# Local attention's layer normalisation, rearranged over three engines in a skewed pipeline

### What is the reference?

```python
def shift_tokens(t):
    a, s = jnp.split(t, 2, -1)
    s = jnp.pad(s, ((0, 0), (1, 0), (0, 0)))[:, :-1]
    return jnp.concatenate([a, s], -1)

def ffn_layer(x, g, bln, W1, b1, W2, b2):
    mu = x.mean(-1, keepdims=True)
    var = ((x - mu) ** 2).mean(-1, keepdims=True)
    xn = (x - mu) / jnp.sqrt(var + 1e-05) * g + bln
    hg = xn @ W1 + b1
    a, gate = jnp.split(hg, 2, -1)
    return a * jax.nn.gelu(gate, approximate=False) @ W2 + b2
```

### Which lines change?

The two passes of four groups become one unrolled sequence over eight. GpSimd makes the shifted copies. VectorE applies the scale and bias right behind its multiplication. On VectorE the centring of group g+3 follows the normalising of group g; on ScalarE the square of g+2 stands between the logarithm and the exponential of g; on TensorE the mean of g+3 follows the variance of g. Four buffers of each kind are used in turn, and waits guard their reuse. The logarithm is written to `rstd` instead of to `sqx`.

```diff
@@ -1495,14 +1495,17 @@
                 if not p and not a:
                     project_out(d, m - 2, u - 2)
 
-            def layer_norm(m, g2):
-
-                for k in range(LN_GROUPS):
-                    pe.wait_ge(sem["shifted"], START + m * LN_GROUPS + k + 1)
-                    pe.matmul(mean_ps[k], R["mean_w"][:, :], xs[:, at_group(g2 * LN_GROUPS + k)], start=True, stop=True).then_inc(sem["mean_done"], 1)
-                for k in range(LN_GROUPS):
-                    pe.wait_ge(sem["sqx_ready"], START + m * LN_GROUPS + k + 1)
-                    pe.matmul(var_ps[k], R["mean_w"][:, :], sqx[:, k, :], start=True, stop=True).then_inc(sem["var_done"], 1)
+            def mean(d, g):
+                pe.wait_ge(sem["shifted"], START + d * NG + g + 1)
+                if g >= 4:
+                    pe.wait_ge(sem["centred"], START + d * NG + g - 3)
+                pe.matmul(mean_ps[g % 4], R["mean_w"][:, :], xs[:, g * GT:(g + 1) * GT], start=True, stop=True).then_inc(sem["mean_done"], 1)
+
+            def variance(d, g):
+                pe.wait_ge(sem["sqx_ready"], START + d * NG + g + 1)
+                if g >= 4:
+                    pe.wait_ge(sem["ln_done"], START + d * NG + g - 3)
+                pe.matmul(var_ps[g % 4], R["mean_w"][:, :], sqx[:, g % 4, :], start=True, stop=True).then_inc(sem["var_done"], 1)
 
             banks = [st_ps[:, 0, :], st_ps[:, 1, :], o_ps[:, 0, :], s_ps[:, 2, :], s_ps[:, 3, :], o_ps[:, 1, :]]
 
@@ -1524,8 +1527,12 @@
 
             with pe.Fori(0, DEPTH) as d:
                 rounds(pe, d, attn)
-                with pe.Fori(0, NG // LN_GROUPS) as g2:
-                    layer_norm(d * (NG // LN_GROUPS) + g2, g2)
+                for g in range(3):
+                    mean(d, g)
+                for g in range(NG):
+                    variance(d, g)
+                    if g + 3 < NG:
+                        mean(d, g + 3)
                 pe.wait_ge(sem["mlp_w"], START + d * 16 + 16)
                 pe.wait_ge(sem["xg_ready"], START + d * NG + NG)
                 for i in range(3):
@@ -1604,23 +1611,21 @@
                     for g in ((2, 3), (4, 5, 6, 7))[m]:
                         shift(g, sem["xs_ready"])
 
-            def layer_norm(m, g2, d):
-
-                act.wait_ge(sem["centred"], START + m * LN_GROUPS)
-                for k in range(LN_GROUPS):
-                    shift(g2 * LN_GROUPS + k, sem["shifted"])
-                for k in range(LN_GROUPS):
-                    act.wait_ge(sem["centred"], START + m * LN_GROUPS + k + 1)
-                    act.activation(sqx[:, k, :], xc[:, k, :], ACT.Square).then_inc(sem["sqx_ready"], 1)
-                for k in range(LN_GROUPS):
-                    act.wait_ge(sem["var_done"], START + m * LN_GROUPS + k + 1)
-                    act.activation(sqx[:, k, :], var_ps[k], ACT.Ln, bias=R["eps"][:, :]).then_inc(sem["ln_done"], 1)
-                for k in range(LN_GROUPS):
-                    act.wait_ge(sem["ln_done"], START + m * LN_GROUPS + k + 1)
-                    act.activation(rstd[k], sqx[:, k, :], ACT.Exp, scale=-0.5).then_inc(sem["rstd_ready"], 1)
-                for k in range(LN_GROUPS):
-                    act.wait_ge(sem["xg_step"], START + m * LN_GROUPS + k + 1)
-                    act.activation(xg[:, bass.ds((g2 * LN_GROUPS + k) * GT, GT)], xc[:, k, :], ACT.Identity, scale=cols[:, 0:1], bias=cols[:, 1:2]).then_inc(sem["xg_ready"], 1)
+            def square_x(d, g):
+                act.wait_ge(sem["centred"], START + d * NG + g + 1)
+                if g >= 4:
+                    act.wait_ge(sem["var_done"], START + d * NG + g - 3)
+                act.activation(sqx[:, g % 4, :], xc[:, g % 4, :], ACT.Square).then_inc(sem["sqx_ready"], 1)
+
+            def log_var(d, g):
+                act.wait_ge(sem["var_done"], START + d * NG + g + 1)
+                if g >= 4:
+                    act.wait_ge(sem["xg_step"], START + d * NG + g - 3)
+                act.activation(rstd[g % 4], var_ps[g % 4], ACT.Ln, bias=R["eps"][:, :]).then_inc(sem["ln_done"], 1)
+
+            def inverse_root(d, g):
+                act.wait_ge(sem["ln_done"], START + d * NG + g + 1)
+                act.activation(rstd[g % 4], rstd[g % 4], ACT.Exp, scale=-0.5).then_inc(sem["rstd_ready"], 1)
 
             banks = [s_ps[:, 2, :], s_ps[:, 3, :], o_ps[:, 1, :]]
             with act.Fori(0, DEPTH) as d:
@@ -1629,10 +1634,13 @@
                 shift(0, sem["xs_ready"])
                 shift(1, sem["xs_ready"])
                 rounds(act, d, attn)
-                act.wait_ge(sem["y_added"], START + (d + 1) * UNITS)
-                act.wait_ge(sem["mlp_w"], START + d * 16 + 16)
-                with act.Fori(0, NG // LN_GROUPS) as g2:
-                    layer_norm(d * (NG // LN_GROUPS) + g2, g2, d)
+                square_x(d, 0)
+                square_x(d, 1)
+                for g in range(NG):
+                    log_var(d, g)
+                    if g + 2 < NG:
+                        square_x(d, g + 2)
+                    inverse_root(d, g)
                 act.preload_act_table_set(GELU)
                 with act.Fori(0, NG) as g:
                     n = d * NG + g
@@ -1674,8 +1682,17 @@
                     sums(u, 0)
                     sums(u, 1)
 
+            def shift(d, g):
+                at = slice(g * GT, (g + 1) * GT)
+                pool.tensor_copy(xs[0:64, at], y[0:64, at])
+                pool.tensor_copy(two(xs[64:128, at])[:, :, 1:SEQ], two(y[64:128, at])[:, :, 0:SEQ - 1]).then_inc(sem["shifted"], 1)
+
             with pool.Fori(0, DEPTH) as d:
                 rounds(pool, d, attn)
+                pool.wait_ge(sem["y_added"], START + (d + 1) * UNITS)
+                pool.sem_inc(sem["copy_begun"], 1)
+                for g in range(NG):
+                    shift(d, g)
 
         @block.vector
         def _(ve):
@@ -1752,14 +1769,18 @@
                 if not p and not a:
                     add_attn(u - 2, m - 2 - (UNITS - NG))
 
-            def layer_norm(m, g2):
-                for k in range(LN_GROUPS):
-                    ve.wait_ge(sem["mean_done"], START + m * LN_GROUPS + k + 1)
-                    ve.wait_ge(sem["xg_ready"], START + m * LN_GROUPS)
-                    ve.tensor_tensor(xc[:, k, :], xs[:, at_group(g2 * LN_GROUPS + k)], mean_ps[k], ALU.subtract).then_inc(sem["centred"], 1)
-                for k in range(LN_GROUPS):
-                    ve.wait_ge(sem["rstd_ready"], START + m * LN_GROUPS + k + 1)
-                    ve.tensor_tensor(xc[:, k, :], xc[:, k, :], rstd[k], ALU.mult).then_inc(sem["xg_step"], 1)
+            def centre(d, g):
+                ve.wait_ge(sem["mean_done"], START + d * NG + g + 1)
+                if g >= 4:
+                    ve.wait_ge(sem["xg_ready"], START + d * NG + g - 3)
+                    ve.wait_ge(sem["sqx_ready"], START + d * NG + g - 3)
+                ve.tensor_tensor(xc[:, g % 4, :], xs[:, g * GT:(g + 1) * GT], mean_ps[g % 4], ALU.subtract).then_inc(sem["centred"], 1)
+
+            def normalise(d, g):
+                ve.wait_ge(sem["rstd_ready"], START + d * NG + g + 1)
+                ve.tensor_tensor(xc[:, g % 4, :], xc[:, g % 4, :], rstd[g % 4], ALU.mult).then_inc(sem["xg_step"], 1)
+                ve.wait_ge(sem["xg_step"], START + d * NG + g + 1)
+                ve.tensor_scalar(xg[:, g * GT:(g + 1) * GT], xc[:, g % 4, :], cols[:, 0:1], cols[:, 1:2], ALU.mult, ALU.add).then_inc(sem["xg_ready"], 1)
 
             lin = [st_ps[:, 0, :], st_ps[:, 1, :], o_ps[:, 0, :]]
 
@@ -1778,8 +1799,13 @@
                 ve.wait_ge(sem["tab_ready"], START + d * 8 + 8)
                 rounds(ve, d, attn)
                 make_tables(d + 1)
-                with ve.Fori(0, NG // LN_GROUPS) as g2:
-                    layer_norm(d * (NG // LN_GROUPS) + g2, g2)
+                ve.wait_ge(sem["mlp_w"], START + d * 16 + 16)
+                for g in range(3):
+                    centre(d, g)
+                for g in range(NG):
+                    normalise(d, g)
+                    if g + 3 < NG:
+                        centre(d, g + 3)
                 for i in range(3):
                     hidden(d * NG, i)
                 with ve.Fori(1, NG) as g:
```

### What does the profiler show before the change?

How to read it: one execution, slowest core, us unless ns; L and a number is a source line. 1 busy time by engine, 2 the same in 40 slices (tenths; PEclk the granted TensorE clock), 3 DMA queues, 4 the chain that set the end, 5 groups by cost and what they waited for, 6 DMA issues and landing times. The chain is left out here.

```text
span 7478.9 us, 243241 instructions
## 1 busy us (share of the span) xinstructions
PE 6351.2 (85%) x103082; PEld 3724.7 (50%) x103082; DVE 4127.6 (55%) x6547; ACT 3126.9 (42%) x5611; POOL 1356.9 (18%) x1171
## 2 busy tenths in 40 slices
PE   7997998777998899799889988997899777698676
PEld 3444665224664566366546645664666222355222
DVE  3444112764664566366546645664676476244776
ACT  4554333553444344444434443444343454323333
POOL 2322000002331233033213312331232000000111
PEclk9999999888999999899989999998999877899877
DMA  0000000001221222022212211221222000000000
GB/s 26 0 0 18 5 0 4 10 11 45 61 62 30 52 62 64 21 57 64 51 28 62 62 35 44 62 62 28 57 62 59 5 0 6 17 0 3 5 0 11
DMA packets 489392, 233.64 MB, mean 31 GB/s; under 512 B 101640, under 2 KB 482192, under 8 KB 488472
## 3 DMA queue, kind: packets, MB, share of 16 engines
q1 hardware_dynamic: 489248, 231.48, 12.6%
HBM read 35.46 MB, written 4.19 MB: 5 GB/s over the span
## 5 line engine op out<-in xcount | busy, mean ns | idle before, releaser
L1700 DVE TENSOR_TENSOR ffn_mn<-ffn_s_ps,ffn_tab 128x1024 f32<-128x1024 f32 x768 | 887.5, 1218 | 267.0 <-ACT ffn_sq L1561 266.8
L1667 POOL TENSOR_TENSOR ffn_qr<-ffn_mn 128x512 f32<-128x512 f32 x384 | 479.9, 1272 | 2283.9 <-PE ffn_s_ps L1399 2246.5
L1365 PE MATMUL ffn_s_ps<-ffn_xs,ffn_wp 128*128 (+1 forms) x1536 | 755.6, 637 | 121.4 <-ACT ffn_xs L1548 66.8
L1567 ACT ACTIVATE ffn_ot<-ffn_st_ps 128x512 f32<-128x512 f32 x384 | 210.9, 595 | 1103.7 <-PE ffn_st_ps L1422 1103.7
L1399 PE MATMUL ffn_s_ps<-ffn_kr,ffn_qr 32*32 32x64 f32 x49152 | 604.1, 229 | 62.9 <-issue 62.9
L1399 PEld LDWEIGHTS ffn_s_ps<-ffn_kr,ffn_qr 32*32 32x32 f32 x49152 | 542.9, 104 | 133.2 <-issue 111.9
L452 ACT ACTIVATE attn_e<-attn_st_ps 128x512 f32<-128x512 f32 x768 | 416.8, 595 | 376.7 <-PE attn_st_ps L372 373.4
L1718 DVE TENSOR_REDUCE ffn_mx<-ffn_s_ps 128x16 f32<-128x1024 f32 x192 | 235.1, 1225 | 587.5 <-PE ffn_s_ps L1399 587.5
L1365 PEld LDWEIGHTS ffn_s_ps<-ffn_xs,ffn_wp 128*128 128x128 f32 x1536 | 293.0, 201 | 492.0 <-issue 451.1
L1561 ACT ACTIVATE ffn_sq<-ffn_s_ps 128x1024 f32<-128x1024 f32 x384 | 392.6, 1025 | 304.6 <-PE ffn_s_ps L1365 304.4
L1051 PE MATMUL ffn_h_ps<-ffn_xs,ffn_w 128*128 128x512 f32 x1024 | 485.1, 621 | 33.6 <-ACT ffn_xs L1092 25.3
(11 more groups left out here) (261 smaller groups left out, 11004.5 us busy)
## 6 DMA issues: line engine op xcount, KB each, us to landing
ffn_vw<-ffn_vs SPq DMA_DIRECT2D x1152, 130.0 KB
ffn_vw<-ffn_vs SPq DMA_DIRECT2D x384, 65.0 KB
ffn_vw<-ffn_vs SPq DMA_DIRECT2D x384, 32.5 KB
ffn_wp<-f_wp SPq DMA_DIRECT2D x25, 256.0 KB, 2.7
ffn_w<-f_w SPq DMA_DIRECT2D x3, 2048.0 KB
ffn_wm<-f_wm SPq DMA_DIRECT2D x6, 580.5 KB, 3.7
ffn_wp<-f_wp SPq DMA_DIRECT2D x25, 128.0 KB, 2.5
ffn_wo<-f_wo SPq DMA_DIRECT2D x24, 128.0 KB, 2.0
```

The source lines that it names most:

```text
L1365: mm = pe.matmul(s_ps[:, 2 * a + z, :], w_qk[:, a, z, :], xs[:, at_group(g)], start=True, stop=True)
L1667: add = pool.tensor_tensor(dst, two(mn[:, a, 0, z, :]), two(mn[:, a, 1, 1 - z, :]), ALU.add)
L1700: op = ve.tensor_tensor(both(mn[:, a, k, :, :]), both(s_ps[:, 2 * a:2 * a + 2, :]), tab[:, a, k, :, :].unsqueeze(2).to_broadcast([128, 2, ...
```

### How fast was the old version?

| what | value |
|---|---|
| time, median of 3 (lowest to highest) | 7491.04 us (7487.15 to 7498.25) |
| the profiled execution: its time, its span | 7480.99 us, 7478.9 us |
| granted TensorE clock, mean | 0.915 |
| busy PE, DVE, ACT, POOL | 85%, 55%, 42%, 18% |

### Faster or slower?

The edit hardly moved the run time (-0.39%).

The changed kernel takes 7456.41 us (median of 9 executions, 7450.76 to 7480.41) against 7491.04 us (the kernel before, also over nine executions: 7487.15 to 7498.25). The ratio is 0.9961 with a 95% interval of 0.9953 to 0.9970, which is 29 us less, between 22 and 35; the medians lie 34.6 us apart. The profiled execution took 7454.74 us, with a span of 7453.0 us.

The account below looks back on a forecast made before the run. Bound by serial normalisation, mostly ScalarE's, 33.1 us in each of six layers; start to 2335.0, five turns of 3.2 us to 2351.0, tail 4.0 to 2355.0: 4.2 us earlier, times six 25 us, so 7465 us (7445 to 7484).

Parts of the forecast that it names:

- What bounds the stage before: In each of six layers, last attention sum to last scaled group: 33.1 us of serial normalisation, mostly on ScalarE.
- The start: Last attention sum to first reciprocal root: slow first products, copies of some 0.61 us, root ending near 2335.0 us.
- The ring: VectorE and ScalarE orders make each group's root wait for the previous one's: 3.2 us a turn, five turns ending at 2351.0.
- The tail, from the sixth root to the last scaled group: The last two groups add little more than three normalisings, 4.0 us, after the five turns.
- The end of the stage: Last scaled group of the layer shown done at 2355.0 us, 4.2 us earlier than before.
- The MLP stays as it is.: The MLP in each layer, behind the normalisation, was to keep its time unchanged.
- The sum: 4.2 us earlier in each layer, times six layers: 25 us off the kernel.
- The way to slower: TensorE at half clock throughout, GpSimd's half-height copies twice 0.61 us: end 1.4 us later per layer, 7499 us.
- The looser ring: VectorE and ScalarE wait less for each other, VectorE's 2.0 us a group sets the pace: some 7436 us.

### Why was the prediction right, and where its steps missed?

The main cause of the measured outcome: in each layer the stage, from the last attention sum to the MLP's first product, went from 33.48 to 29.18 us, 25.8 us over six layers where the kernel gained 29 (between 22 and 35), because the shifted copies of the later groups no longer wait for the first four groups to be through. With nothing but the copies moved to GpSimd and the two passes kept, the stage was already 28.56 us. It went no further because, in the new orders, VectorE and ScalarE wait for each other in a ring of 3.08 us that is gone through five times: with ScalarE's exponential put ahead of its square the stage fell to 23.51 us. The prediction of 7465 us (7445 to 7484) held the measured 7456 us.

Point by point:

- *What bounds the stage before.* Serial work, mostly ScalarE's: it was busy for 30.32 of the 33.13 us to the last scaled group, as said; in the changed kernel it is 15.47 of 29.04.
- *The start.* I had the first reciprocal root end 8.9 us behind the last attention sum, since the first products would be slow; it ended after 9.07 us, and the granted clock was 0.64 over TensorE's first three means. But I let GpSimd's copies leave VectorE alone, and they did not: eight small table operations ahead of the first centring took 4.96 us instead of 2.19, and the first turn 3.33 us instead of 3.08 (3.08 too when ScalarE made the copies). The slowed tables cost nothing: with the tables moved behind the normalisation the stage stayed at 29.22 us. TensorE's slow means held the first root there, and the second root came 12.4 us behind the last sum in every layer, however early the first, as VectorE's multiplication between them took up to 1.13 us beside a copy.
- *The ring.* Root, VectorE's multiplication, scaling, centring, square, root: predicted 3.2 us a turn, measured 3.08. The scaling was mis-sized, 0.55 us for a measured 0.46 from its start to the next one's, as I took time to grow in proportion to the columns. That the order sets the pace was shown twice: with the exponential put ahead of the square, and nothing else changed, the stage fell to 23.51 us; with the scaling put behind the next centring it fell to 25.69 us, with turns of 2.51.
- *The tail, from the sixth root to the last scaled group.* Predicted 4.0 us, measured 4.31. The last variance product ran at half clock (2.08 us where those in the turns take 1.12) and held up the last logarithm. With the scaling put behind the next centring, one layer in six had this slow product, and its stage was 26.12 us against 25.60 to 25.63 in the others: it costs 0.5 us. What decides whether it is slow was not isolated.
- *The end of the stage.* Predicted 28.9 us behind the last sum, measured 29.04. That this is so near is partly luck: the turns came out 0.34 us shorter in all, the start 0.15 and the tail 0.31 longer.
- *"The MLP stays as it is."* It lost 0.4 us a layer, 2.4 us in all: its first eight product passes took 5.40 us in the layer shown, where 5.16 were needed before. With GpSimd's copies alone in the two-pass kernel it lost 5.1 us. The prediction had put this at nothing.
- *The sum.* 25 us predicted, 25.8 less 2.4 measured in the parts that the change touches, 23.4. The two profiled executions lie 25.9 us apart, the medians 34.6, and the ratio gives 29. Only one execution of each was profiled, so where the excess over 23.4 lies is not shown; the stretches that the change leaves alone vary by enough, five intervals of attention rounds by up to 6.5 us each.
- *The way to slower* (half clock throughout, copies twice as slow, 7499 us) did not come: half clock was seen at the start and in the last variance product, and the copies took 0.60 and 0.61 us, 0.95 at most. *The looser ring* (7436 us, VectorE's 2.0 us a group) did not come either. It is near what the kernel with the swapped exponential gave: 7431 us, VectorE busy for 19.78 of 23.36 us. By the prediction's own sum, five turns of 2.0 instead of 3.2 us give 7430 and not 7436.

What I had not seen is that the parts of the change don't add. Copies on GpSimd alone, with the two passes kept, made the stage 28.56 us; the joined sequence alone, with ScalarE making the copies in its idle time, 28.61 us; both together 29.18. Either frees the later copies from the first pass, and the ring of 3.08 us, which is the same whoever makes the copies, then takes what the other would bring. Between these three the kernels' times do not decide (ratios 0.9971, 0.9962 and 0.9961, intervals overlapping); the stage does. The joined kernel with GpSimd's copies is 0.57 us behind the one with ScalarE's; its slower first turn (0.25 us) is made up for by its earlier start (0.21), and 0.52 us is the last variance product at half clock. Two things were not run: the joined sequence with its later copies held back until the first four groups are through, and the scaling moved to VectorE by itself, so its share in the joined kernels' gain is open.

### What carries over to other kernels?

When a pipeline is skewed over engines that run in program order, write down each engine's order and look for the ways from an operation of group g back to the same operation of a later group: the ring that takes the longest per group it advances, with its handovers, gives the pace. The busiest engine's own work is only one of these rings; here it needed 1.9 us a group, and the pace was 3.08. Two adjacent lines swapped on ScalarE were worth 5.7 us a layer, more than the 4.3 us of moving the copies and the scaling between engines and joining the passes. Before work is moved to a third engine, see whether it fits into the time in which its present engine waits: ScalarE's copies of 1.34 us a group fitted into its 1.36 us of idle time in a turn, and the turn stayed at 3.08.

### What did the runs show of the hardware?

Beside GpSimd's copies, eight 256-column scalings on VectorE took 4.96 us, one for each copy of 0.61 us plus its gap, against 2.19 us without them and 2.19 us again when ScalarE made the copies; centrings, with one input in PSUM, took no longer (0.67 to 0.69 us), while a multiplication of two SBUF tensors, 0.69 us alone, took 0.77 us beside a copy in the changed kernel and up to 1.15 us with the exponential put first, and one copy took 0.95. The Trainium skill, in SBUF — State Buffer, "SBUF: two separate sides", has VectorE and GpSimd lock a shared pair of ports for a whole instruction, the other being fully blocked, if VectorE's operation is in a 2-port mode, or has two SBUF inputs and GpSimd's reads SBUF; this trace agrees, with 0.62 us per table instead of 0.27.

The scaling of 512 columns took 0.545 us and that of 256 columns 0.348 us, so the second 256 columns cost 0.20 us. A `tensor_tensor` with one input in PSUM took 0.69 us for 512 columns and 1.215 us for 1024, so 0.26 us for 256 more. The Trainium skill, in VectorE: DVE Perf Modes, "The perf-mode tier table", has a `tensor_scalar` of fp32 in SBUF run at twice the pace of a `tensor_tensor`; in these traces it is faster too, but by a factor of 1.3 for the added columns, and why it is less than two here was not isolated.

The granted clock in the stage of the layer shown was 0.79 before, 0.83 with the change and 0.93 with the exponential first, and TensorE was idle for 14.6, 10.6 and 6.1 us of it. The idle time just ahead of a product does not tell its clock: in the changed kernel the last variance product took 2.08 us, at half clock, after 1.96 us of idle time, and the one before it 1.12 us, at full clock, after the same 1.96 us. With VectorE's scaling put behind the next centring, the last one took 1.12 us in five layers and 2.07 us in one, after 1.38 us of idle time each time.
